# Attention with exact top-k selection: the verdict and part of the directions move from VectorE to GpSimd, and the second threshold leaves rows up to 7.5 ranks off where they are

### What is the reference?

```python
draft = einsum('bhqd,bhkd->bhqk', qr, kr) + causal_mask     # 32 heads, 8 KV heads, HD 32, 2048 x 2048
_, draft_indices = jax.lax.top_k(draft, num_remain)          # num_remain = 205
mask = -inf everywhere, 0 at draft_indices, -inf in the future
attn = softmax(draft / sqrt(HD) + mask)
out = (attn @ v) @ Wo.T
```

### Which lines change?

The verdict (`bad`) is computed by three GpSimd operations in a new function `judge`, which takes its turn between `fold` and `first_update`, and no longer by two VectorE operations at the end of `choose`. In positions where `ahead` holds, the bit pattern that turns the keys is made by two GpSimd operations, a clamp to two constants whose bit patterns are the two wanted masks; elsewhere VectorE makes it as before. The buffer of patterns is doubled. The second update moves a row only if its squared count is above 7.5 squared; before, 6.6 squared.

```diff
+FLIP_LOW, FLIP_BOTH = 2.0 ** -63 - 2.0 ** -87, 2.0 - 2.0 ** -23
+        tab[r, TAB_HALF] = 2 * k - width - 0.5
...
+    turned_by_pool = [sum(ahead(q) for q in range(p)) for p in range(N + 1)]
...
-                    gp.tensor_scalar(one, q1, (WINDOW - 0.4) ** 2, None, ALU.is_gt)
+                    gp.tensor_scalar(one, q1, (WINDOW + 0.5) ** 2, None, ALU.is_gt)
...
@@ selectors
+                    if ahead(p):
+                        link(gp.tensor_scalar(side[:, :], sgn[:, p % 3, 2, :], b.tab[:, tile_of[p], TAB_HALF:TAB_HALF + 1],
+                                              4.0, ALU.subtract, ALU.mult))
+                        gp.tensor_scalar(turns[:, p % 2, :], side[:, :], FLIP_LOW, FLIP_BOTH, ALU.max, ALU.min)\
+                            .then_inc(sm["turn"], 1)
...
+                def judge(p):
+                    pool.wait_ge(sm["dk"], chosen[p + 1])
+                    if p >= 2 and chosen[p - 1]:
+                        pool.wait_ge(sm["flagged"], chosen[p - 1])
+                    signs, product = (judged[:, j, :] for j in range(2))
+                    link(gp.tensor_scalar(signs, dk[:, p % 2, 1, :], 1.0, None, ALU.min))
+                    link(gp.tensor_tensor(product, signs, dk[:, p % 2, 0, :], ALU.mult))
+                    gp.tensor_scalar(bad[:, p % 2, :], product, 0.0, None, ALU.is_le).then_inc(sm["bad"], 1)
...
                     if here(j + 1):
                         fold(j + 1)
+                    if searching(j):
+                        judge(j)
                     if searching(j + 2):
                         first_update(j + 2)
...
                 def directions(p):
+                    if ahead(p):
+                        dve.wait_ge(sm["turn"], turned_by_pool[p + 1])
+                        return
                     dve.wait_ge(sm["sign"], sign_no[p, 2, REP - 1] + 1)
                     link(v.tensor_scalar(dirn[:, :], sgn[:, p % 3, 2, :], b.tab[:, tile_of[p], TAB_TURN:TAB_TURN + 1],
                                          None, ALU.is_ge))
-                    link(v.tensor_scalar(flip[:, :], dirn[:, :], 29, 0x1FFFFFFF, ALU.logical_shift_left,
-                                         ALU.bitwise_or))
+                    link(v.tensor_scalar(turns[:, p % 2, :].bitcast(I32), dirn[:, :], 29, 0x1FFFFFFF,
+                                         ALU.logical_shift_left, ALU.bitwise_or))
...
@@ choose
-                    dve.wait_ge(sm["dk"], chosen[p + 1])
-                    link(v.scalar_tensor_tensor(verdict[:, :], dk[:, p % 2, 1, :], 1.0, dk[:, p % 2, 0, :], ALU.min, ALU.mult))
-                    v.tensor_scalar(bad[:, p % 2, :], verdict[:, :], 0.0, None, ALU.is_le).then_inc(sm["bad"], 1)
```

More of the change, by code:

```diff
@@ L45 @@
 WINDOW = 7
-(TAB_Z, TAB_SLOPE, TAB_K, TAB_COUNT, TAB_OPEN, TAB_INVN, TAB_TURN, TABS) = range(8)
+(TAB_Z, TAB_SLOPE, TAB_K, TAB_COUNT, TAB_OPEN, TAB_INVN, TAB_TURN, TAB_HALF, TABS) = range(9)
 GAP = 2.0 ** -19
+FLIP_LOW, FLIP_BOTH = 2.0 ** -63 - 2.0 ** -87, 2.0 - 2.0 ** -23
 U = 3
@@ L778, in phase_b @@
         dirn = sb("dirn", [P, REP], I32)
-        flip = sb("flip", [P, REP], I32)
+        side = sb("side", [P, REP])
+        turns = sb("turns", [P, 2, REP])
+        judged = sb("judged", [P, 2, REP])
         near = sb("near", [P, REP, 8])
@@ L782, in phase_b @@
         dk = sb("dk", [P, 2, 2, REP])
-        verdict = sb("verdict", [P, REP])
         bad = sb("bad", [P, 2, REP], BF16)
@@ L798, in phase_b @@
         psum = b.psum
-        sm = semaphores(nc, ctx, "fill rs evac sign t1 t2 df sel key dk top bad flagged flg mask go st ex pv ot otr norm mf "
+        sm = semaphores(nc, ctx, "fill rs evac sign t1 t2 df turn sel key dk top bad flagged flg mask go st ex pv ot otr norm mf "
                         "vchain pchain", "b")
@@ L1175, in directions @@
                                          None, ALU.is_ge))
-                    link(v.tensor_scalar(flip[:, :], dirn[:, :], 29, 0x1FFFFFFF, ALU.logical_shift_left,
-                                         ALU.bitwise_or))
+                    link(v.tensor_scalar(turns[:, p % 2, :].bitcast(I32), dirn[:, :], 29, 0x1FFFFFFF,
+                                         ALU.logical_shift_left, ALU.bitwise_or))
                 def nearest(p, h):
+                    flip = turns[:, p % 2, :].bitcast(I32)
                     z = keys[:, h % 2, 0:width[p]]
@@ L1189, in choose @@
                     bits = near[:, :, :].bitcast(I32)
-                    link(v.tensor_tensor(bits, bits, wide(flip[:, :]), ALU.bitwise_xor))
+                    link(v.tensor_tensor(bits, bits, wide(turns[:, p % 2, :].bitcast(I32)), ALU.bitwise_xor))
                     link(v.tensor_scalar(bits, bits, 2, None, ALU.logical_shift_left))
@@ L1229, in fall_back @@
                         then(v.tensor_copy(one_js[:, :], js[:, p % 2, :, head].rearrange("p j o -> p (j o)")))
-                        then(v.tensor_copy(turn, flip[:, head]))
+                        then(v.tensor_copy(turn, turns[:, p % 2, head].bitcast(I32)))
                         then(v.tensor_scalar(z0.bitcast(I32), s.bitcast(I32), 2, turn, ALU.logical_shift_right,
```

### What did one profiled run look like?

The page is one execution under the profiler, slowest core; times in us unless marked ns, Lnnn a source line. Parts: engine busy times, 40 slices in busy tenths (PEclk is TensorE's granted clock), DMA queues, the critical chain, the costliest instruction groups (busy, mean ns, idle before and its releaser), DMA issues. The chain is left out here.

```text
span 3954.5 us, 54267 instructions
## 1 busy us (share of the span) xinstructions
PE 3221.4 (81%) x15864; PEld 1498.5 (38%) x15864; DVE 3179.6 (80%) x6410; ACT 2664.7 (67%) x4577; POOL 1420.4 (36%) x3980
## 2 busy tenths in 40 slices
PE   6999957888598778887886678898777889887997
PEld 3444423333243333333433333343333334333444
DVE  4777759899898798998986899998698999882333
ACT  1222228898598688987886799898688988881111
POOL 1222215343244543443454343444444444350000
PEclk9999977999799889999997899999989999998998
DMA  3111121000010110000101000010110000002221
GB/s 121 67 69 67 67 69 24 11 10 10 6 23 16 26 31 11 10 10 7 25 20 35 13 13 10 9 24 13 25 31 11 13 8 10 13 17 99 80 80 48
DMA packets 221896, 123.85 MB, mean 31 GB/s; under 512 B 188196, under 2 KB 206884, under 8 KB 221476
## 3 DMA queue, kind: packets, MB, share of 16 engines
q1 hardware_dynamic: 221476, 119.36, 10.7%
HBM read 76.28 MB, written 42.99 MB: 30 GB/s over the span
## 5 line engine op out<-in xcount | busy, mean ns | idle before, releaser
L939 PE MATMUL banks<-pT,v_sb 128*65 128x512 f32 x2176 | 1148.9, 611 | 70.9 <-ACT oT L1043 69.5
L1028 ACT ACTIVATE pT<-banks 128x512 f32<-128x512 f32 x1088 | 635.7, 592 | 340.4 <-PE banks L911 335.4
L1158 DVE TENSOR_SCALAR_CACHE_REDUCE sc<-banks 128x1024 f32<-128x1024 f32 (+7 forms) x768 | 674.6, 904 | 73.5 <-PE banks L888 45.6
L886 PE MATMUL banks<-k_sb,q_sb 128*128 128x512 bf16 (+3 forms) x1280 | 475.9, 372 | 258.5 <-DVE sc L1158 222.0
L1185 DVE MAX8 near<-keys 128x8 f32<-128x256 f32 (+14 forms) x480 | 653.4, 1361 | 16.5
L1019 ACT ACTIVATE junk<-sc,tiny 128x256 fp8e4<-128x256 f32 (+14 forms) x480 | 598.9, 1250 | 37.2 <-DVE sc L1170 35.8
L1019 ACT ACTIVATE junk<-sc,t_all 128x256 fp8e4<-128x256 f32 (+14 forms) x480 | 600.4, 1251 | 33.2 <-DVE sc L1158 32.1
L905 PE MATMUL banks<-q_sb,k_sb 128*128 128x512 bf16 x1088 | 430.1, 395 | 214.5 <-ACT pT L1028 97.0
L1019 ACT ACTIVATE junk<-sc,tt 128x256 fp8e4<-128x256 f32 (+14 forms) x480 | 597.8, 1248 | 4.2 <-POOL tt L1069 4.2
L888 PE MATMUL banks<-k_sb,q_sb 96*128 96x512 bf16 (+3 forms) x1280 | 463.9, 373 | 0.0
L911 PEld LDWEIGHTS banks<-eye,mk 128*128 128x128 bf16 x4352 | 347.0, 100 | 280.4 <-issue 35.6
(11 more groups left out here) (230 smaller groups left out, 4394.6 us busy)
## 6 DMA issues: line engine op xcount, KB each, us to landing
q_sb<-scratch_qk SPq DMA_DIRECT2D x896, 32.0 KB, 1.9
scratch_qk<-parts SPq DMA_DIRECT2D x16, 960.0 KB, 3.7
a_x<-in_x SPq DMA_DIRECT2D x16, 512.0 KB, 4.4
scratch_x<-a_x SPq DMA_DIRECT2D x16, 512.0 KB, 3.0
scratch_attn<-o_sb SPq DMA_DIRECT2D x128, 64.0 KB, 1.6
c_xn<-scratch_attn SPq DMA_DIRECT2D x16, 512.0 KB, 3.7
c_x<-scratch_x SPq DMA_DIRECT2D x16, 512.0 KB, 4.6
out<-c_x SPq DMA_DIRECT2D x16, 512.0 KB, 2.6
```

The source lines that it names most:

```text
L886: nc.tensor.matmul(r_slot(n)[:, j:j + wj], q_sb[:, p % QS, 0, h, :], k_sb[:, group[p] % 2, 0, col:col + wj], start=True, stop=False)
L939: nc.tensor.matmul(psum[0:VP, 6, :], v_sb[:, group[p] % 2, kb, :], pT[:, n % PTS, :], start=(kb == 0), stop=(kb == blocks[p] - 1)).then_in ...
L1028: nc.scalar.activation(pT[:, tn % PTS, :], psum[:, 4 + n % 2, :], ACT.Exp, scale=SCALE)\
L1158: v.tensor_scalar(sc[:, p % SCS, h, c * CHUNK:c * CHUNK + w], r_slot(n)[:, 0:w], 0.0, None, ALU.add, ALU.max, accum_out=mx[:, p % 4, c, h: ...
```

### How long did it take before?

| | before |
|---|---|
| median of 3 runs | 3960.39 us (3957.46 to 3961.6) |
| profiled execution, its time | 3956.24 us |
| profiled execution, span | 3954.5 us |
| PE busy | 3221.4 us, 81% |
| DVE busy | 3179.6 us, 80%, 6410 instructions |
| ACT busy | 2664.7 us, 67% |
| POOL busy | 1420.4 us, 36%, 3980 instructions |
| granted TensorE clock | 0.942 |

### What was expected?

No single engine was taken as full in the middle stage; VectorE is busiest, and selection end, then differences, order a position. Gains 30 + 10 + 20 = 60 us gave 3900 us; predicted 3903 us, range 3865 to 3940.

### What happened to the run time?

Run time went down by 1.1%.

The changed kernel takes 3920.11 us (3916.31 to 3925.14) where the kernel before takes 3960.99 us beside it: ratio 0.989, 95% interval 0.9876 to 0.9904. Timed again on another chip it gave 0.9889 (0.9873 to 0.9904). The forecast was 3903 us in a range of 3865 to 3940, so the time is inside, 17 us above its centre.

The account below looks back on a forecast made before the run.

Parts of the forecast that it names:

- Fallbacks: Second update's wider dead zone: removes an overshoot, so one or two of four fallbacks go, about 20 us gained.
- Verdict: Two VectorE instructions between thresholds and differences, removed: 39 us with gaps at 120 positions, about 30 us counted as path.
- Directions: Two VectorE instructions leave some 55 wide positions, at most 25 us; GpSimd about as long, VectorE slack; 10 us counted.
- The late verdict: On GpSimd beside differences: some 3 us later, apparently with slack; slower side, flag matmul held about 2 us, about 4030 us.

### Why was the prediction right in its time, and where its parts were wrong?

The main cause of the 1.1% is the fallback: a wider dead zone of the second threshold move brought the fallbacks from four to one. With that constant alone changed the kernel took 3921.69 us, 0.9887 of before; the whole change gave 0.989. The two moves from VectorE to GpSimd cancel each other: the verdict's gives 12 to 18 us and the directions' costs 15 to 19 us beside it. The total was forecast within 17 us by luck in part: one part too small made up for two too large.

- **Fallbacks: forecast 20 us, for one or two of four gone; measured 45 us for three.** The mechanism was right. A row exactly 7 ranks off lies within the eight nearest and only risks an overshoot when moved. The price was nearly right: an estimated 19 us on VectorE, in the trace 14.8 to 19.0 us, and 15 to 16.5 us of the kernel's time (with the branch never taken the kernel took 66 us less). What failed is the number of fallbacks that would go.
- **Verdict: forecast 30 us; measured 12 us when moved alone (3955.54 us beside 3967.17), and 18 us beside the new threshold (ratio 0.9841 against 0.9887, on two chips).** The step "it stands directly between the thresholds and the differences, so most of it is path" is half right. Left out altogether, it gave about 21 us of the 47 us that 120 times 0.39 us make. In the wide position looked at, ScalarE's wait for the difference did shrink by 0.39 us (from 1.35 to 0.96 us). In the narrow one ScalarE was behind in its own queue, and the time came back as a longer wait for TensorE's flag (0.26 to 0.67 us).
- **Directions: forecast 10 us gained; measured 5 us lost when moved alone (ratio 1.0019), and beside the other parts 15 us lost on one chip (3919.78 against 3904.32 us, the latter with GpSimd's operations running unused) and 19 us by ratios of two chips (0.9889 against 0.9841).** This is the step of the prediction that had the wrong sign. It held that GpSimd needs about as long and that VectorE has slack there. GpSimd doesn't: where VectorE waits for ScalarE's last count, the keys start 0.83 us behind it by GpSimd and 0.53 us by VectorE. And freed time on VectorE was worth nothing there: with the directions left out altogether nothing was gained, and VectorE's wait for scores grew from 80.8 to 106.9 us. Where the loss comes from is open. Lateness is one candidate: one direction instruction run twice on VectorE cost 26 us. But in the changed kernel the keys start later in 35 wide positions and earlier in 17, only 4 us later in sum, and its ordinary steps are as long as with the directions on VectorE. It has more single long steps, in which VectorE idles 1 to 3 us behind the branch around the fallback without a cause that the profile shows: 32.4 us in front of that memset, against 20.7 us. With the directions moved alone this idle grew by less, from 25.0 to 29.6 us, as did the loss. That both go together is seen; that one causes the other wasn't tested.
- **The late verdict: forecast to have slack, and it had.** In a wide position its three operations took 1.12, 1.02 and 1.07 us beside the differences, yet were done 2.4 us ahead of the flag matmul. The Trainium skill, "SBUF — State Buffer", section "Who interferes with whom", states that a VectorE instruction in a two-port mode and a GpSimd operation exclude each other, and that the one issued first holds the shared ports for its whole instruction. By that rule, the trace agrees: the four differences took 4.60 us, and each of the three operations took about as long as one of them.

Two versions beat both kernels: the new threshold with the verdict on GpSimd and the directions left on VectorE, 3904.28 us (0.9841, interval 0.9825 to 0.9858), and the new threshold with nothing moved to GpSimd and the verdict set behind the four differences on VectorE, 3904.07 us (0.985, interval 0.9835 to 0.9864).

### What carries over to other kernels?

Count how often a rare, data-dependent branch runs before counting instructions: three branches of 15 to 19 us outweighed 360 instructions of about 0.2 us moved off the busiest engine. Small work on a busy engine is worth moving only if someone waits for what follows it, and reordering it on the same engine may then give the same. An operation made while its engine waits for the input anyway gains nothing on an engine that answers later. Before a loss of 0.5% is put down to one such delay, hold the ordinary steps of both traces against each other, apart from the single long ones: here the ordinary ones were equal.

### What did the runs show of the hardware that was not expected?

A pair of linked GpSimd operations on 128x4 took 0.31 and 0.23 us against 0.23 and 0.17 us on VectorE, and the hand-over between engines made it 0.83 against 0.53 us from the last count to the first use. A GpSimd pair that nobody waited for, 60 times, cost nothing measurable (0.9846 against 0.9841). In front of the first VectorE instruction behind the branch around the fallback, VectorE idled 1 to 3 us in some positions though the branch was not entered, 20.7 us in all in one kernel and 32.4 us in another. Inside the fallback each of the tiny VectorE instructions, 0.15 to 0.18 us long, took about 0.25 us with its drain, and VectorE idled for 1.01 us behind it.
